# Non-causal attention in two 64-row halves of TensorE, and weights laid out on the host

## What was changed

In the non-causal attention the 1024 keys are cut in two halves of 512, and each half has 64 rows of its own in every operand: 16 rows of q (or k), 16 row terms (those of the half's own keys), 31 column terms and one row for the negated maximum. So that 31 column terms are enough, the relative positions give each column term less that of the last column, which shifts all scores of a query by the same amount. A score is now three matmuls over 64 rows (high, low, and a cross product of the high query part with the low key part) in place of two over 97, and a row maximum is one over 63 rows. Matmuls on rows 0 to 63 and on rows 64 to 127 alternate. The exponential is taken in 512 columns.

The weights of the second layer come transposed from the host, and the code that transposed them in three stages is gone; the first expert weight is loaded a stage earlier. The causal attention is as it was.

```diff
 def relative_positions(nc, hbm, qT):
+        diff = sb("rp_diff", [D2, IMG, IMG, 4])
-                        lhs = diag[a][:, IMG - 1 - at:2 * IMG - 1 - at, :].rearrange("c k j -> c (k j)")
+                        lhs = (diff[:, at, :, :] if a == 0 else diag[a][:, IMG - 1 - at:2 * IMG - 1 - at, :]).rearrange("c k j -> c (k j)")
...
+            nc.vector.memset(diff[64:D2, :, :, :], 0.0).then_inc(differed, 1)
+            dve.wait_ge(built, 4)
+            for at in range(IMG):
+                nc.vector.tensor_tensor(diff[0:64, at, :, :], diag[0][0:64, IMG - 1 - at:2 * IMG - 1 - at, :],
+                                        diag[0][0:64, 2 * IMG - 2 - at, :].unsqueeze(1).broadcast_to([64, IMG, 4]), ALU.subtract).then_inc(differed, 1)
...
-def attention(nc, hbm, tag, causal):
+def relative_attention(nc, hbm):
-    SLOTS = 4
-    ROWS = 96
-    DEPTH = 5
+    SLOTS = 3
+    HB = 64
+    KT = QC // 2
+    UNITS = 4 * QC
+    EARLY = 8
+    GROUPS_ = UNITS // 2
+    RING, BANKS = 3, 4
+    DEPTH = 4
+    MAXES = [(1 - u % 2, u // 2 // QC, u // 2 % QC) for u in range(UNITS)]
+    UNITED = [(u % 2, u // 8, u // 4 % 2, u // 2 % 2) for u in range(UNITS)]
+    WEIGHED = {7: 0, 11: 1, 15: 2, 3: 3}
+    OUT_AT, TURN_AT = 6, 13
...
+                    for a in range(2):
+                        g = HB * a
+                        sp.dma_start(X[g:g + HD, s, :, :], pair_rows("qT", p)).then_inc(loaded_x, 16)
+                        sp.dma_start(X[g + HD:g + 2 * HD, s, :, :].rearrange("k j n -> k (j n)"), rel_rows("relh", p, HD * a, HD * a + HD)).then_inc(loaded_x, 16)
+                        sp.dma_start(X[g + 2 * HD:g + HB, s, :, :].rearrange("k j n -> k (j n)"), rel_rows("relw", p, 0, IMG)).then_inc(loaded_x, 16)
...
+                        for name, tile in (("khi", K), ("klo", E_)):
+                            sp.dma_start(tile[HB * a:HB * a + HD, s, :, :].bitcast(F32), pair_rows(name, p)[:, :, 512 * a:512 * a + 512]).then_inc(loaded_k, 16)
...
+                    waits(sp, (loaded_c, 32), (loaded_m, 32 * p),
+                          (split, p + 1),
+                          (turn_used, p + 1))
+                    for a in range(2):
+                        row = HB * a + HB - 1
+                        sp.dma_start(Qh[row:row + 1, s, :, :].rearrange("a j (c n) -> a (j c) n", n=P).bitcast(F32),
+                                     Mt[:, :].bitcast(F32)).then_inc(loaded_m, 16)
...
+            def max_unit(t, u):
...
+                rows = slice(HB * a, HB * a + HB - 1)
+                nc.tensor.matmul(ring[:, b, :], Qh[rows, s, j, c * P:c * P + P], K[rows, s, j, :],
+                                 start=True, stop=True).then_inc(max_ready, 1)
+            def score(t, kind, u):
...
+                if kind == "high":
+                    need(pe, w_ready, UNITS * p + u - BANKS + 1)
+                q = slice(512 * h, 512 * h + 512)
+                rows = slice(HB * a, HB * a + HB)
+                keys = (E_ if kind == "cross" else K)[rows, s, j, P * kt:P * kt + P]
+                mm = nc.tensor.matmul(sc[:, u % BANKS, :], keys, (Ql if kind == "low" else Qh)[rows, s, j, q], start=(kind == "high"), stop=(kind == "cross"))
...
+            def step(t):
+                for g in range(GROUPS_):
+                    x, y = 2 * g, 2 * g + 1
+                    if t.has(3) and g == 0:
+                        pe.wait_ge(split, t.item(3) + 1)
+                        pe.wait_ge(loaded_m, 32 * (t.item(3) + 1))
+                    score(t, "high", x)
+                    max_unit(t, (x + EARLY) % UNITS)
+                    score(t, "low", x)
+                    score(t, "high", y)
+                    score(t, "cross", x)
+                    score(t, "low", y)
+                    max_unit(t, (y + EARLY) % UNITS)
+                    score(t, "cross", y)
+                    if g in WEIGHED:
+                        d = 4 if WEIGHED[g] == KT - 1 else 3
+                        if t.has(d):
+                            weigh(t.item(d), t.slot(d), WEIGHED[g])
...
 def project_qkv_1(nc, hbm):
-            for a, name in enumerate("qkv"):
-                sp.dma_start(wraw[:, 2 * a:2 * a + 2, :], hbm[f"L1_attn_w_{name}"].rearrange("(o r) c -> r o c", o=2)).then_inc(loaded_w, 16)
+            sp.dma_start(wT[:, :, :], hbm["laid_qkv"]).then_inc(loaded_w, 16)
...
 def route_and_sort(...)
+            nc.scalar.dma_start(w2[:, :, :], hbm["laid_W2"]).then_inc(loaded_w, 16)
+            nc.scalar.dma_start(w3[:, :, :], hbm["laid_W3"]).then_inc(loaded_w, 16)
```

More of the change, by code:

```diff
@@ L418, in _ @@
             take(dve, nc.vector.tensor_copy, taken_v, 1)
-def attention(nc, hbm, tag, causal):
-    SLOTS = 4
-    ROWS = 96
+def relative_attention(nc, hbm):
+    SLOTS = 3
+    HB = 64
     QC = S // P
[L435 to L443, removed]
-    DEPTH = 5
[L445 to L451, removed]
+    KT = QC // 2
[4 more added lines that the diff above has]
+    DEPTH = 4
+    n = PAIRS
+    MAXES = [(1 - u % 2, u // 2 // QC, u // 2 % QC) for u in range(UNITS)]
+    UNITED = [(u % 2, u // 8, u // 4 % 2, u // 2 % 2) for u in range(UNITS)]
+    WEIGHED = {7: 0, 11: 1, 15: 2, 3: 3}
+    OUT_AT, TURN_AT = 6, 13
+    RINGED = []
+    for g in range(GROUPS_):
+        RINGED += [("max", (2 * g + EARLY) % UNITS), ("max", (2 * g + 1 + EARLY) % UNITS)]
+        if g == OUT_AT:
+            RINGED.append(("out", 0))
+        if g == TURN_AT:
+            RINGED.append(("turn", 0))
+    with cleared_semaphores(nc) as sem, ExitStack() as ctx:
+        sb = lambda name, shape, dt=F32: ctx.enter_context(nc.sbuf_tensor(f"a0_{name}", shape, dt))
+        pb = lambda name, shape: ctx.enter_context(nc.psum_tensor(f"a0_{name}", shape, F32))
+        ident, pat = sb("ident", [P, P]), sb("pat", [P, S // 2])
+        X = sb("X", [P, SLOTS, 2, S])
+        Qh, Ql = sb("Qh", [P, SLOTS, 2, S], F32R), sb("Ql", [P, SLOTS, 2, S], F32R)
+        K = sb("K", [P, SLOTS, 2, S // 2], F32R)
+        E_ = sb("E", [P, SLOTS, 2, S // 2], F32R)
@@ L472, in attention @@
[L472 to L478, removed]
@@ L479, in attention @@
-        n = PAIRS
-        CONSTANTS = 16 * (3 if causal else 2)
-        BUILDS = 1 if causal else 3 * SLOTS
-        block = ctx.enter_context(nc.Block())
[L484 to L492, removed]
+        loaded_c, filled, built = sem("a0_loaded_c"), sem("a0_filled"), sem("a0_built")
@@ L494, in pair_rows, with rel_rows @@
+        block = ctx.enter_context(nc.Block())
         def pair_rows(name, p):
             return hbm[name].rearrange("b (r j c) n -> (b r) c j n", j=2, c=HD)[bass.ds(p, 1)].rearrange("a c j n -> c (a j) n")
+        def rel_rows(name, p, first, last):
+            rows = hbm[name].rearrange("b g (k r j) n -> (b g) k r (j n)", r=2, j=2)[bass.ds(p // 2, 1), first:last, bass.ds(p % 2, 1)]
+            return rows.rearrange("g k r n -> k (g r n)")
         @block.sync
@@ L499, in _ @@
             sp.dma_start(ident[:, :], hbm["ident"]).then_inc(loaded_c, 16)
[L500 to L504, removed]
-            def step(t):
[L507 to L528, removed]
@@ new lines, in _ @@
+            sp.dma_start(pat[:, :], hbm["pattern"]).then_inc(loaded_c, 16)
+            def step(t):
+                if t.has(0):
+                    p, s = t.item(0), t.slot(0)
+                    waits(sp, (loaded_c, 32), (loaded_x, 96 * p),
+                          (split, p - SLOTS + 1))
+                    for a in range(2):
[3 more added lines that the diff above has]
+                        sp.dma_start(X[g + 2 * HD:g + HB, s, :, :].rearrange("k j n -> k (j n)"), rel_rows("relw", p, 0, IMG)).then_inc(loaded_x, 16)
@@ L529, in step @@
                 if t.has(1):
                     p, s = t.item(1), t.slot(1)
[L531 to L537, removed]
+                    waits(sp, (filled, 1), (built, 2 * SLOTS), (loaded_k, 64 * p),
+                          (sc_ready, UNITS * (p - SLOTS + 1)))
@@ L538, in step @@
+                    for a in range(2):
+                        for name, tile in (("khi", K), ("klo", E_)):
+                            sp.dma_start(tile[HB * a:HB * a + HD, s, :, :].bitcast(F32), pair_rows(name, p)[:, :, 512 * a:512 * a + 512]).then_inc(loaded_k, 16)
+                if t.has(2):
+                    p, s = t.item(2), t.slot(2)
+                    waits(sp, (loaded_c, 32), (loaded_v, 16 * p),
+                          (pv_done, KT * (p - SLOTS + 1)))
                     sp.dma_start(V[:, s, :, :, :].rearrange("p c j e -> p (c j e)"),
@@ L544, in _ @@
         def _(pool):
+            nc.gpsimd.memset(E_[:, :, :, :].bitcast(F32), 0.0).then_inc(filled, 1)
             def step(t):
-                if t.has(1) and not causal:
+                if t.has(1):
                     p, s = t.item(1), t.slot(1)
-                    waits(pool, (loaded_c, 32), (loaded_x, 16 * LOADS * (p + 1)),
+                    waits(pool, (filled, 1), (loaded_x, 96 * (p + 1)),
                           (sc_ready, UNITS * (p - SLOTS + 1)))
```

(213 more changed lines are left out.)

202 lines of the change are left out of this document (49 added, 153 removed).

## The program it belongs to

```python
attn = jnp.einsum('bqc,bkc->bqk', q * SCALE, k)
rel_h = jnp.einsum('bhwc,hkc->bhwk', r_q, Rh)
rel_w = jnp.einsum('bhwc,wkc->bhwk', r_q, Rw)
attn = (attn.reshape(b * NUM_HEADS, h, w, h, w) + rel_h[:, :, :, :, None] + rel_w[:, :, :, None, :]).reshape(b * NUM_HEADS, n, n)
attn = jax.nn.softmax(attn, axis=-1)
out = jnp.einsum('bqk,bkc->bqc', attn, v)
```

## Where the time went without the edit

| | us |
|---|---|
| median of 3 runs | 4565.54 |
| lowest, highest | 4565.17, 4692.43 |
| time of the profiled execution | 4578.14 |
| its span | 4576.2 |
| TensorE busy with matmuls | 3982.0 (87%) |
| VectorE busy | 2365.5 (52%) |
| ScalarE busy | 1845.6 (40%) |
| GpSimd busy | 787.9 (17%) |

### One profiled run, no edit

The page is one execution under the profiler, slowest core; times in us unless marked ns, Lnnn a source line. Parts: engine busy times, 40 slices in busy tenths (PEclk is TensorE's granted clock), DMA queues, the critical chain, the costliest instruction groups (busy, mean ns, idle before and its releaser), DMA issues. The chain is left out here.

```text
span 4576.2 us, 76763 instructions
## 1 busy us (share of the span) xinstructions
PE 3982.0 (87%) x23468; PEld 2581.7 (56%) x23469; DVE 2365.5 (52%) x4631; ACT 1845.6 (40%) x3168; POOL 787.9 (17%) x618
## 2 busy tenths in 40 slices
PE   7985999999999999996877999999699995329992
PEld 3454555555555555555664555555488885216661
DVE  2324766666666666634555777777233333012222
ACT  1221355555555555553332666666422321202221
POOL 2002122222222222202330000000111110040005
PEclk9966899999999999998995999999799997569996
DMA  4535222222222222205662222222411110231113
GB/s 115 165 130 179 48 40 50 39 50 39 50 39 50 39 50 39 43 9 156 195 198 70 77 74 75 74 75 66 128 42 45 52 31 29 76 104 36 36 36 117
DMA packets 249565, 339.24 MB, mean 74 GB/s; under 512 B 44833, under 2 KB 182330, under 8 KB 246396
## 3 DMA queue, kind: packets, MB, share of 16 engines
q1 hardware_dynamic: 235628, 305.72, 25.3%
q0 software_dynamic: 13840, 32.26, 2.4%
HBM read 184.50 MB, written 152.57 MB: 74 GB/s over the span
## 5 line engine op out<-in xcount | busy, mean ns | idle before, releaser
L760 DVE TENSOR_REDUCE a_Mh<-a_ring 128x1 f32<-128x512 f32 x1536 | 1025.1, 687 | 374.8 <-PE a_ring L587 370.2
L715 ACT ACTIVATE a_W<-a_ps_sc 128x1024 f32<-128x1024 f32 x768 | 781.3, 1024 | 847.4 <-PE a_ps_sc L619 834.1
L587 PE MATMUL a_ring<-a_K,a_A 96*128 96x512 f32 x1536 | 638.5, 438 | 49.8 <-DVE a_K L735 48.6
L1027 DVE TENSOR_REDUCE a_Mh<-a_ring 128x1 f32<-128x512 f32 (+3 forms) x1152 | 569.6, 550 | 151.1 <-PE a_ring L915 110.1
L988 ACT ACTIVATE a_W<-a_sc 128x512 f32<-128x512 f32 (+3 forms) x1152 | 509.0, 492 | 309.5 <-PE a_sc L932 294.1
L618 PE MATMUL a_ps_sc<-a_A,a_K 96*128 96x512 f32 x1536 | 614.8, 400 | 0.4 <-ACT a_W L715 0.4
L619 PE MATMUL a_ps_sc<-a_B,a_K 97*128 97x512 f32 x1536 | 609.9, 397 | 0.0
L587 PEld LDWEIGHTS a_ring<-a_K,a_A 96*128 96x128 f32 x1536 | 286.5, 194 | 365.9 <-DVE a_Mh L760 251.8
L910 PE MATMUL a_ring<-a_K,a_A 48*128 48x512 f32 (+3 forms) x1152 | 445.3, 453 | 31.0 <-DMA a_K<-scratch_khi 26.5
L928 PE MATMUL a_sc<-a_A,a_K 49*128 49x512 f32 (+3 forms) x1152 | 414.1, 418 | 0.1
L635 PE MATMUL a_ps_o<-a_W,a_V 128*32 128x512 f32 x3072 | 409.1, 605 | 0.1
(11 more groups left out here) (228 smaller groups left out, 4818.7 us busy)
## 6 DMA issues: line engine op xcount, KB each, us to landing
a_V<-scratch_v SPq DMA_DIRECT2D x96, 256.0 KB, 3.3
scratch_v<-n_vst SPq DMA_DIRECT2D x8, 1536.0 KB, 6.5
scratch_relw<-rp_relw SPq DMA_DIRECT2D x3, 4096.0 KB, 11.7
scratch_relh<-rp_relh SPq DMA_DIRECT2D x3, 4096.0 KB, 11.7
a_X<-scratch_qT SPq DMA_DIRECT2D x96, 128.0 KB, 3.3
a_X<-scratch_relw SPq DMA_DIRECT2D x48, 256.0 KB, 4.0
a_X<-scratch_relh SPq DMA_DIRECT2D x48, 256.0 KB, 4.8
scratch_ctx<-a_octx POOLq DMA_DIRECT2D x192, 64.0 KB, 2.2
```

The lines of the kernel that those rows point to most:

```text
L587: mm = nc.tensor.matmul(ring[:, b, 0:w], A[0:ROWS, s, j, c * P:c * P + P], K[0:ROWS, s, j, o:o + w], start=True, stop=not diagonal)
L715: nc.scalar.activation(weights(u, o, S), scores(u, o, S), ACT.Exp).then_inc(w_ready, 1)
L760: nc.vector.tensor_reduce(Mh[:, j, c, o // 512:o // 512 + 1], ring[:, RINGED.index((kind, u)) % RING, 0:w], AX.X, ALU.max).then_inc(max_us ...
L1027: nc.vector.tensor_reduce(Mh[:, t.slot(d), 1 - u % 2, c, o // 512:o // 512 + 1], ring[:, bank, 0:w], AX.X, ALU.max).then_inc(max_used, 1)
```

## Timing with the edit

New time over old: 0.911, so faster.

| | before | after |
|---|---|---|
| median, us | 4568.68 | 4156.89 |
| lowest, highest | 4565.17, 4692.43 | 4153.27, 4177.1 |
| span of the profiled execution | 4576.2 | 4156.8 |
| TensorE busy, us | 3982.0 | 3581.4 |
| VectorE busy, us | 2365.5 | 2268.5 |

The ratio is 0.911, 95% interval 0.9073 to 0.9148: 412 us less, where 135 were forecast (4565 to 4430), and outside the forecast range of 4300 to 4600 us. The 4692.43 us is an execution in a slower state, and the ratio leaves it out.

A forecast was written before the change was run, and what follows sets the result against it. TensorE was taken to bound the non-causal attention before and after. The terms gave 4565 - 139 + 9 - 15 - 5 = 4415, plus 15 us for the negated maxima: 4430 us, range 4300 to 4600.

The forecast's parts named there:

- What set the pace: Non-causal attention: TensorE sets the pace before and after; VectorE, at 21.4 of 29.8 us, is still not the limit.
- The cost of two matmuls on two halves: Non-causal attention: 0.30 to 0.31 us per pair of matmuls, 19.5 us for 64; 139 us less over 48 head pairs.
- The maxima that land late: Non-causal attention: negated maxima land only two groups ahead of their first use, adding 15 us.
- The relative positions: Relative positions: differences for the column terms add about 9 us of VectorE work ahead of TensorE.
- The shorter pipeline: Non-causal attention: one step less of pipeline fill saves about 5 us.
- The host-laid weights: Three stages: transposes go away, those in routing hardly on the path; 15 us saved in all.
- The other side: Non-causal attention: 0.37 us a matmul pair, 1.5 us wait a head pair for maxima; near 4690 us; slower 0.13.

## Looking back

### Why the prediction was wrong

**What set the pace: right.** The forecast said that TensorE sets the pace of the non-causal attention and would still do so. It was busy 1209 of 1212 us of the stage afterwards, with VectorE at 973.

**The cost of two matmuls on two halves: wrong, and the main cause.** The change makes 128 half-height matmuls for a pair of heads in place of 96 full ones. The forecast read from the causal stage, which already worked in halves, that the next matmul on a half comes 0.34 us after a 512-column one, settled on 0.30 to 0.31 us a pair of matmuls, and so got 19.5 us. In the changed kernel it is 0.23 us wherever nothing interrupts the stream, the same as for one matmul alone: 64 x 0.233 = 14.9 us. This term alone was 4.6 us a pair too dear, 221 us over 48 pairs, of the 273 us by which the forecast missed. With every matmul put on one half, and nothing else changed, the kernel took 4814 us and a pair of heads 39.0 us in place of 25.7. The difference of 13.3 us is nearly all of the 14.9 us that a second set of 64 starts costs. So the main cause of the gain is that the halves overlap completely: 22.4 us of matmuls for a pair of heads became 14.9 us. What remains beside the matmuls (products with V, transposes, waits) was 9.8 us before, 10.8 after and 9.2 on one half, so the new schedule by itself gave 0.6 us a pair at most. The kernel with all matmuls on one half is 6.8 us a pair slower than the kernel before, about the 32 matmuls more that it makes (7.5 us).

The Trainium skill says in TensorEngine Tiling, section Key Properties, that different tiles can run their weight loads and matmuls in parallel, and in Theoretical Speedup that two row tiles give up to 2x. This trace agrees: two starts within 0.01 us, and two matmuls every 0.23 us where one half alone starts one.

**Why 0.34 us was misread.** The causal matmuls that were read came behind masking matmuls of 64 columns, which start 0.04 us apart, and their own weight loads were not hidden. The sign was in the records. Their length was 0.47 and 0.50 us, where a matmul with a hidden load has 0.39 to 0.40, and their weight loads started 0.03 and 0.00 us before them and not 0.23. The forecast's upper value, 0.37 us, was counted across the halves, from a score at 2809.73 to the mask of the other half's maximum at 2810.10. The kernel before shows the same pair of numbers where no halves are at work. In its non-causal stage, on 96 rows, the first matmul after a product with V is 0.50 us long and the next comes 0.34 us later, the one after that 0.24 us later:

```profile
1200.77 0.19 PEld L587 LDWEIGHTS a_ring<-a_K,a_A 96*128 96x128 f32 x1 [0.84 <-DVE a_Mh L760]
1200.78 0.50 PE L587 MATMUL a_ring<-a_K,a_A 96*128 96x512 f32 x1
...
1201.12 0.40 PE L618 MATMUL a_ps_sc<-a_A,a_K 96*128 96x512 f32 x1
...
1201.36 0.40 PE L619 MATMUL a_ps_sc<-a_B,a_K 97*128 97x512 f32 x1
```

And its causal stage, with both halves at work, has the short distance too. These rows show a score with a hidden load and the mask behind it, then the loads of the two matmuls that were read:

```profile
2806.79 0.19 PEld L928 LDWEIGHTS a_sc<-a_A,a_K 49*128 49x128 f32 x1
...
2807.02 0.40 PE L928 MATMUL a_sc<-a_A,a_K 49*128 49x512 f32 x1
...
2807.26 0.23 PE L932 MATMUL a_sc<-a_eye,a_mask 64*128 64x64 bf16 x2
...
2809.70 0.19 PEld L928 LDWEIGHTS a_sc<-a_A,a_K 49*128 49x128 f32 x1
...
2809.76 0.18 PEld L910 LDWEIGHTS a_ring<-a_K,a_A 48*128 48x128 f32 x1
```

The score that starts at 2807.02 is 0.40 us long, and its mask follows after 0.24 us. Between 2600 and 3200 us there are 37 such scores of at most 0.41 us, most of them beside a matmul of the other half, and their masks come a median 0.24 us later. For the 188 maxima of 0.46 us or more it is 0.34 us. So 0.34 us was not the rate of two halves at once but the price of an exposed load. The same pattern stands in the changed kernel at each first matmul after a product with V (0.34 us, length about 0.50), and 0.23 us from there on. That it is the short masks that leave the load exposed is argued from these records; the run without masks could not show it, as VectorE's reductions then held TensorE back.

**The maxima that land late: no cost seen.** The forecast added 15 us for negated maxima that are stored only two groups ahead of their first use. In the waits of the changed kernel TensorE waits for that store once in the whole stage, for 1.1 us.

**The relative positions: right, and given back.** The forecast put the differences of the column terms at 9 us; the first matmul there came 11.1 us later (272.0 to 283.1 us). But the key pattern of the attention, which held back the first maximum before, is now built in 2.1 us in place of 32.3. The first maximum now waits for the loads of the keys instead and came 1.7 us earlier.

**The shorter pipeline: more than forecast.** The forecast took 5 us for one step less. From the last maximum to the first matmul of the projections 85.4 us pass in place of 100.6, and with the laid weights alone it was 99.9, so about 15 us came from the attention's shorter end.

**The host-laid weights: mis-sized and for the wrong reason.** The forecast counted TensorE's transposes, called them hardly on the path, and took 15 us for three stages. With the laid weights alone the kernel took 54 us less. By the traces it was 66: 81 us less in feed-forward and routing, 11 us more from the causal attention to the feed-forward, and 7 us more in the projections. The transposes were not the main point. SyncE's queue spent 104 us issuing the loads in the given layout, and the token rows stood behind them, whose scatter does set the end of that stage. Moving only these loads to ScalarE's queue, with the transposes kept, cut the stage by 47 us. The forecast named the scatter beside TensorE's waits and did not ask what it waits for: GpSimd's wait of 157 us for the first token row was in the waits of that stage.

**The other side.** The forecast's way to a slower kernel, 0.37 us a pair of matmuls and 1.5 us of waiting for the maxima, did not occur.

### What to carry to other kernels

When the cost of an instruction is taken from another stage, read whether its record is of a hidden or an exposed weight load: the length (0.39 against 0.50 us here) and the start of its load tell it, and neighbours that are short make the same instruction look half as dear again. Splitting a contraction of 96 rows into two halves of 64 paid although it made a third more matmuls, because 128 in two halves are 64 starts against 96. For loads, look at the queue that issues them, and at what stands behind them in the same program, before counting bytes or transposes.

### What was not expected of the hardware

TensorE does not start matmuls in program order across its halves. With runs of four on one half and then four on the other, the fourth matmul of the program started 0.33 us before the second, and the whole kernel lost 75 us, where the estimate for in-order starts was over 300 (22.4 us of matmuls a pair in place of 14.9). The Trainium skill says in TensorE: Matmul & The Clock Gate, section The mechanism, that matmuls start and end strictly in program order, and that a weight load overlaps a running matmul only on another row group. This case disagrees on both. The starts are told above; across the halves they left program order, and on each half they kept it in that timeline. For the loads, with all matmuls on one half they still started every 0.23 us, so the loads ran beside the matmuls of the same half. The measurement decides.

The causal attention has the same code in all kernels but the one without masks, yet from first to last maximum it took 791.7 us before, 770.0 in the changed kernel, 787.5 with the laid weights alone, 791.3 with runs of four and 788.0 with all matmuls on one half. The granted clock goes with it. Windows of the stage's start, before and after (us; busy of TensorE, its weight loads, VectorE, ScalarE and GpSimd; then the share of the full clock that was granted, here 0.75 and 0.93; then the DMA share and GB/s):

```profile
2426.00:2600.00 174.00, 171.60 (x1507) 101.79 (x1507) 122.07 (x260) 90.87 (x203) 10.54 (x14) 0.75 0.25 68
```

```profile
2100.00:2300.00 200.00, 196.99 (x2034) 117.73 (x2036) 157.83 (x343) 122.00 (x278) 15.02 (x20) 0.93 0.27 76
```

The rest of the stage had 1.00 in both. In the runs of four the stage's start had 0.77, and with the laid weights alone 0.78. So about 22 of the 419 us between the profiled executions are a clock that came back sooner from its lower level (1.2 of 2.4 GHz). What decides when it does is open: all these kernels had the same projections ahead of the stage, up to the transposes of their weights. How much of it is in the 412 us between the medians is open too. The executions of the changed kernel lay between 4153 us (mean granted clock 0.914) and 4177 us (0.907), those of the kernel before beside the experiments between 4553 us (0.917) and 4579 us (0.907).
